# A fused attention and mixture-of-experts layer: expert products for two blocks at once, with re-laid weights

## The chip, the cores and the metric

The kernel runs on one core of one Trainium2 chip, in float32. The metric is the device time of one execution in microseconds, the median of several. A core has TensorE (PE, matrix products into PSUM), VectorE (DVE), ScalarE (ACT), GpSimd (POOL) and SyncE (SP, which here only issues DMA transfers). They run side by side and wait for each other on semaphores.

## The reference, cut to what matters

```python
x = L0_attn_x                                   # 16 sequences x 256 tokens x 128
x = x + attention(layernorm(x))                 # 16 heads of 64
x = x + ffn(layernorm(x))

def ffn(x):                                     # 4096 tokens, 160 experts, 8 of them per token
    probs = sigmoid(x @ router_w.T + expert_bias)
    top_w, top_idx = top_k(probs, 8)
    top_w = top_w / (sum(top_w) + 1e-9) * 2.5
    h1 = silu(einsum('th,eih->eti', x, w_gate))         # 128 -> 64
    routed = einsum('eti,ehi->th', h1 * combine, w_down) # 64 -> 128
    shared = silu(x @ w_gate_shared.T) @ w_down_shared.T
    return routed + shared
```

## The kernel before, in words

**Stages.** The first part (up to about 650 us) is attention, sequence by sequence. While it runs, the router picks eight experts for each token and GpSimd scatters copies of the normalized token rows into `slot_x` in HBM, sorted by expert. The rows lie in 832 blocks of 64 rows, each block of one expert. The second part takes the blocks in 104 groups of eight (`GB = 8`), numbered 0 to 103, four groups to a turn (`RING = 4`), so turn `it` holds groups `4 it` to `4 it + 3`. The third part, which overlaps the second, brings each token's eight result rows back and adds them.

**One group `n`.** SP loads its 512 rows into `xb`. TensorE transposes them (`transposes`, L631, four products), ScalarE copies them out of PSUM (`evac`, L797, into `xbT`). TensorE multiplies each block by the gate weights of its expert (`gates`, L643, eight products of 64 columns into `psS`), ScalarE applies silu (`silu`, L803, into `h_b`), TensorE multiplies by the down weights (`downs`, L654, eight products, of which four run at a time in the four quarters of the array), ScalarE copies the result out of PSUM (`outputs`, L827, two copies into `y_b`), and SP stores it in `block_y` (`store_y`, L388). TensorE's loop body is transposes of group n, gates of n - 1, downs of n - 2.

**Weights.** All experts' weights lie in `w_all` in SBUF, 192 numbers per partition and expert (64 gate, 128 down). Which expert a block has is known only at run time, so for each block one copy brings its 192 numbers from a place read from a table (`experts_of`, L272) to `w_b`, a ring of four groups. `copied_by_dve` (L99) says how many of a group's eight copies VectorE makes (`weights_of`, L1350, copies on L1355): five in groups 2 to 6 (`W_EARLY`), all eight in groups 7 to 27, four from group 28 on (`W_LATE`). ScalarE makes the others (L834). VectorE may start on group n when the downs of n - 4 are done (semaphore `y_ps`), and the gates of n wait for the copies (`w_cp`, `wa_cp`).

**Gathers.** `gather(n)` on GpSimd fetches for tile n (128 tokens, 32 tiles) eight times 128 rows from `block_y`, one indirect DMA each (L990), into `yg`, a ring of four tiles. Three things can hold a gather:

- the rows must be stored: tiles 2b and 2b + 1 need the stores of groups 0 to 24 + 4b - 1 (`sty`; all 104 for b of 14 and 15), so the first gather needs the store of group 23;
- the ring: tile n needs the first four VectorE steps of the combination of tile n - 4 (`ys_ok`, the step on L1370);
- the pace: every third gather (`PACE = 3`) waits until TensorE has transposed a certain number of groups, `min(27 + i//2, 33 + i//3, 104)` for gather i (`xt2_ps`).

VectorE combines a tile in five steps (`combine`, L1362 to L1372). Its order is written out: from turn 10 on, after the weight copies of the four groups of turn 10 + j it combines tiles `TILES_BY[j]` to `TILES_BY[j+1] - 1`, that is 0; 1, 2; 3; 4, 5; 6; and so on: tile 0 after group 43, tile 1 after group 47. Groups 28 to 35 are mixed with the last work of the router (L1426 to L1445).

**Shared expert.** In turns 9 to 24 two more products (L612, L616) of a sequence's 256 tokens stand between a turn's first two groups.

## Time and profile before

| | us |
|---|---|
| median of 3 executions | 1049.75 (1048.97 to 1050.29) |
| the profiled execution | 1048.8 |
| its span in the trace | 1047.0 |
| first gather begins | 715.4 |
| last gather begins | 1040.4 |

The groups' transposes, gates and downs run from about 656 to 950 us. All rows below give the start in us from the span's beginning and the length in us; where `x8` stands, eight instructions in a row are put together and the length is that of all. The granted TensorE clock (PEclk) is 1.00 at 2.4 GHz and 0.50 at 1.2 GHz.

### The profile page before, as it was taken

To read this page: it belongs to the slowest core of one execution; us is meant where nothing else is said; L and a number is where in the kernel's file an instruction comes from. 1 tells how busy PE (TensorE), PEld (TensorE's weight loads), DVE (VectorE), ACT (ScalarE), POOL (GpSimd) and SP (SyncE) were. 2 spreads that over 40 slices of the span, in tenths; PEclk is the share of its full clock that TensorE was granted. 3 is DMA by queue.
4 is the path that set the end of the run, shared out by engine and by line. 5 is a ranking of instruction groups with operands and counts; after the bars stand their busy time and mean duration, and the time that the engine had idled before them with its cause. 6 is when DMAs were issued, how large, how long until landed. Compare 5 with 4: busy or idle time off the path is not lost.

```text
span 1047.0 us, 30540 instructions
## 1 busy us (share of the span) xinstructions
PE 865.7 (83%) x8800; PEld 667.7 (64%) x8800; DVE 741.1 (71%) x2514; ACT 771.2 (74%) x2408; POOL 707.3 (68%) x884
## 2 busy tenths in 40 slices
PE   6999999999999999999999997898788766564000
PEld 5777777777777777777777775676566554443000
DVE  5568888888878868888888888677467555554223
ACT  6888888888888878888888887689989855565000
POOL 3235676677677766776776776635777777777775
PEclk9999999999999999999999999699999977778555
DMA  7915654444443313222222214688888766665221
GB/s 236 384 47 228 249 209 157 169 168 185 169 171 148 110 68 100 70 70 99 71 70 98 73 64 167 194 289 277 263 255 277 247 195 195 185 198 170 57 59 52
DMA packets 75993, 169.99 MB, mean 162 GB/s; under 512 B 13856, under 2 KB 24416, under 8 KB 75936
## 3 DMA queue, kind: packets, MB, share of 16 engines
q1 hardware_dynamic: 57248, 133.63, 36.1%
q0 software_dynamic: 16384, 33.59, 11.1%
q10 hardware_dynamic: 2304, 2.10, 0.6%
q8 instruction: 25, 0.41, 0.2%
q14 instruction: 32, 0.26, 0.1%
HBM read 66.50 MB, written 102.76 MB: 162 GB/s over the span
## 4 chain that ended last, share of the span: by engine, by line
PE 60%; POOL 12%; issue 9%; DVE 8%; ACT 6%; DMA 3%; ACTq 2%; DVEq 1%; POOLq 0%; SPq 0%
PE psS L454 12%; PE psO L532 11%; POOL yg L990 10%; PE psY L445 9%; PE psT L482 9%; PE psVM L445 5%; PE psA L494 5%; PE psS L643 3%; PE psT L631 2%; ACT p_sb L758 2%; DMA block_y<-y_b 2%; ACT w_b L834 1%; PE psO L654 1%; ACTq L272 1%; PE psY L654 1%
## 5 line engine op out<-in xcount | busy, mean ns | idle before, releaser
L990 POOL DMA_INDIRECT yg<-block_y,pos_u x256 | 248.2, 969 | 100.6 <-issue 74.4
L963 POOL DMA_INDIRECT slot_x<-xn_src,slot_u x240 | 244.9, 1020 | 99.3 <-issue 53.5
L758 ACT ACTIVATE p_sb<-psS,negmax 128x256 f32<-128x256 f32 x512 | 236.0, 474 | 99.6 <-DVE negmax L1314 99.2
L925 POOL TENSOR_SCALAR p_sb<-p_sb,rinv 128x256 f32<-128x256 f32 x256 | 142.8, 566 | 114.6 <-DVE rinv L1263 111.0
L1314 DVE TENSOR_REDUCE negmax<-psS 128x2 f32<-128x512 f32 x256 | 164.0, 682 | 28.2 <-PE psS L454 27.9
L454 PE MATMUL psS<-qk_sb 64*128 64x256 f32 x1024 | 145.8, 403 | 2.3 <-ACT p_sb L758 2.3
L321 ACT COPY pT_sb<-psT 128x512 f32<-128x512 f32 x256 | 140.8, 617 | 4.2 <-PE psT L482 4.2
L532 PE MATMUL psO<-pT_sb,v_sb 128*64 128x256 f32 x1024 | 138.8, 391 | 1.6 <-ACT pT_sb L321 1.1
L482 PE MATMUL psT<-ident,p_sb 128*128 128x128 f32 x1024 | 133.4, 273 | 2.3 <-POOL p_sb L925 2.3
L1355 DVE COPY w_b<-w_all 128x192 f32 x497 | 104.2, 274 | 41.9 <-issue 18.4
L643 PE MATMUL psS<-xbT,w_b 128*64 128x64 f32 x1664 | 78.2, 242 | 49.7 <-DVE w_b L1355 34.7
L482 PEld LDWEIGHTS psT<-ident,p_sb 128*128 128x128 f32 x1024 | 115.3, 141 | 3.7 <-POOL p_sb L925 2.9
L643 PEld LDWEIGHTS psS<-xbT,w_b 128*64 128x64 f32 x1664 | 64.0, 150 | 71.5 <-issue 56.1
L1362 DVE TENSOR_TENSOR yg<-yg,wE_res 128x1024 f32<-128x1024 f32 x31 | 38.0, 1226 | 99.8 <-DMA yg<-block_y,pos_u 99.8
L454 PEld LDWEIGHTS psS<-qk_sb 64*128 64x128 f32 x1024 | 88.7, 187 | 25.4 <-issue 7.7
L532 PEld LDWEIGHTS psO<-pT_sb,v_sb 128*64 128x64 f32 x1024 | 64.9, 136 | 61.3 <-issue 41.9
L758 ACT ACTIVATION_READ_ACCUMULATOR p_sb<-psS,negmax 128x1 f32 x512 | 104.0, 203 | 0.0
L834 ACT COPY w_b<-w_all 128x192 f32 x335 | 94.4, 369 | 3.0 <-issue 2.6
L631 PE MATMUL psT<-ident,xb 128*128 128x128 f32 x416 | 75.0, 308 | 18.0 <-ACT x_res L791 15.3
L494 PE MATMUL psA<-wo_sb,oT_sb 128*128 128x128 f32 x512 | 80.2, 279 | 0.6 <-DVE oT_sb L1320 0.5
L736 ACT COPY qk_sb<-psY 128x512 f32<-128x512 f32 x128 | 76.1, 595 | 3.3 <-PE psY L445 1.7
L631 PEld LDWEIGHTS psT<-ident,xb 128*128 128x128 f32 x416 | 48.6, 153 | 39.5 <-ACT x_res L791 19.2
(181 smaller groups left out, 1882.9 us busy)
## 6 DMA issues: line engine op xcount, KB each, us to landing
block_y<-zero SPq DMA_DIRECT2D x26, 1024.0 KB
xb<-slot_x SPq DMA_DIRECT2D x104, 256.0 KB
block_y<-y_b SPq DMA_DIRECT2D x96, 256.0 KB
slot_x<-zero SPq DMA_DIRECT2D x15, 1024.0 KB
w_all<-in_wgd_dram SPq DMA_DIRECT2D x16, 960.0 KB
slot_x<-zero SPq DMA_DIRECT2D x1, 11264.0 KB, 42.4
yg<-block_y,pos_u POOLq DMA_INDIRECT x256, 2.5
slot_x<-xn_src,slot_u POOLq DMA_INDIRECT x240
```

What stands on the lines that cost most here:

```text
L321: copy(pT_sb[:, (g - 3) % 2, h].rearrange("p a t -> p (a t)"), psT[:, h, :]).then_inc(s[f"pt{h}_ok"], 1)
L445: m = pe.matmul(dst, wsl[a], xsl[c], start=(n == 0), stop=(n == 2))
L454: m = pe.matmul(psS[:, h, qt * SEQ:(qt + 1) * SEQ], qk_sb[r, par, 0, qt * P:(qt + 1) * P], qk_sb[r, par, 1, :], start=True, stop=True)
L482: m = pe.transpose(psT[:, h, kt * SEQ + qt * P:kt * SEQ + (qt + 1) * P], p_sb[:, (g - 3) % 2, h, qt, kt * P:(kt + 1) * P], ident[:])
L532: m = pe.matmul(psO[h * DH:(h + 1) * DH, 0, 0:SEQ], v_sb[:, (g - 3) // 2 % 2, kt, (g - 3) % 2, h * DH:(h + 1) * DH], pT_sb[:, (g - 3) % 2, ...
L631: m = pe.transpose(psT[:, par, i * P:(i + 1) * P], xb[:, r, i, :], ident[:])
L643: m = pe.matmul(psS[half, par, cols], w_b[:, RING - 1 - r, i, 0:INTER], xbT[:, par, :, i * P // GB:(i + 1) * P // GB], start=True, stop=True)
L758: act.activation(p_sb[:, (g - 1) % 2, h, qt, :], psS[:, h, qt * SEQ:(qt + 1) * SEQ], ACT.Exp, bias=negmax[:, (g - 1) % 2, h, qt:qt + 1], s ...
L925: pool.tensor_scalar(pq, pq, rinv[:, (g - 2) % 2, k // 2, k % 2:k % 2 + 1], 1.0, ALU.mult, ALU.mult).then_inc(s["pn_ok"], 1)
L963: pool.indirect_dma_start(slot_x, bass.IndirectOffsetOnAxis(ap=slot_u[:, int(last), i, j:j + 1], axis=0), (xn2 if last else xn2_src)[:, i, ...
L990: pool.indirect_dma_start(yg[:, r, k, :], None, block_y, bass.IndirectOffsetOnAxis(ap=pos_u[:, n, k:k + 1], axis=0)).then_inc(gat_last if ...
L1314: dve.tensor_reduce(negmax[:, (g - 1) % 2, h, :], psS[:, h, :].rearrange("p (i k) -> p i k", i=TB), AX.X, ALU.max, negate=True).then_inc(s ...
```

## The change

- `w_b` has another layout. Two experts' weights are laid into one another: 64 numbers of one, 64 of the other, and so on, so that a block's 192 numbers become three runs of 64 with 64 numbers of another block between them. This holds for all groups and for both engines' copies. The partner of block i is i + 2.
- From group 28 on (`JOINT_FROM`) one gate product takes two experts' gate weights (128 columns) and two blocks' rows (128 columns). Half of its result, each expert on the other's block, is not used. One down product takes the rows of two blocks (128) and two experts' down weights (256 columns); half of that is not used either. So four gate and four down products take the place of eight and eight.
- ScalarE then picks the used quarters out: silu in two steps of 64 partitions, results in four copies of 64 partitions.
- `W_LATE` goes from 4 to 6.
- GpSimd's pace: every sixth gather waits instead of every third. What gather i then waits for is the same, `min(27 + i//2, 33 + i//3, 104)` groups, since `PACE` is 6 and the new divisor `PACE_PER` is 3.

```diff
-W_EARLY, W_LATE = 5, 4
+W_EARLY, W_LATE = 5, 6
-PACE, PACE_HEAD, PACE_FROM = 3, 27, 33
+PACE, PACE_PER, PACE_HEAD, PACE_FROM = 6, 3, 27, 33
+JOINT_FROM = 28
+JOINT = (0, 1, 4, 5)
-        w_b = sb("w_b", [P, RING, GB, INTER + D])
+        w_b = sb("w_b", [P, RING, GB // 2, 1 + D // INTER, 2, INTER])
+        def pair_of(i):
+            return i % 2 + 2 * (i // 4), i // 2 % 2
+        def weights_at(r, i):
+            c, h = pair_of(i)
+            return w_b[:, RING - 1 - r, c, :, h, :]
+        def weights_from(e):
+            return w_all[:, bass.ds(e, 1), :].rearrange("p o (k i) -> p (o k) i", i=INTER)
+                for i in JOINT if is_joint(n, share) else ():
+                    c, _ = pair_of(i)
+                    m = pe.matmul(psS[:, par, c * 2 * HB:(c + 1) * 2 * HB],
+                                  w_b[:, RING - 1 - r, c, 0].rearrange("p h i -> p (h i)"),
+                                  rows_of[:, par, i:i + 3:2], start=True, stop=True)
+                for i in (0, 2, 4, 6) if is_joint(n, share) else ():
+                    k, j = i // 2 % 2, i // 4
+                    half = slice(k * INTER, (k + 1) * INTER)
+                    m = pe.matmul(ps[k][:, 0, j * 2 * D:(j + 1) * 2 * D], hidden[half, par, j * 2 * HB:(j + 1) * 2 * HB],
+                                  w_b[half, RING - 1 - r, 2 * j:2 * j + 2, 1:, k, :], start=True, stop=True)
-                        pool.wait_ge(s["xt2_ps"], min(PACE_HEAD + i // 2, PACE_FROM + i // PACE, NGRP))
+                        pool.wait_ge(s["xt2_ps"], min(PACE_HEAD + i // 2, PACE_FROM + i // PACE_PER, NGRP))
-                    m = dve.tensor_copy(w_b[:, RING - 1 - r, i, :], w_all[:, bass.ds(e, 1), :].rearrange("p o i -> p (o i)"))
+                    m = dve.tensor_copy(weights_at(r, i), weights_from(e))
```

VectorE's program at the end of group 28's weight copies and the start of group 29's, before and after. A name is the tile written and the tile read, then the shape written; `TENSOR_LOAD blk_i` reads the table and `ISA` sets a copy's source.

```order
L1355 ISA
L1355 COPY w_b<-w_all 128x192
L1165 MAX_INDEX e_of<-slot,placed 128x8 x2
L272 TENSOR_LOAD blk_i
L1355 ISA
L1355 COPY w_b<-w_all 128x192
```

```order
L1397 ISA
L1397 COPY w_b<-w_all 128x3x64
L1207 MAX_INDEX e_of<-slot,placed 128x8 x2
L274 TENSOR_LOAD blk_i
L1397 ISA
L1397 COPY w_b<-w_all 128x3x64
```

The order of the steps is the same. A copy writes 3 runs of 64 where it wrote one of 192, and from group 28 on six such pairs of rows stand in a group where there were four.

TensorE's program for one group in the last turns, before and after.

```order
L631 MATMUL psT<-ident,xb 128x128 x4
L643 MATMUL psS<-xbT,w_b 64x64 x8
L654 MATMUL psO<-w_b,h_b 64x128
L654 MATMUL psA<-w_b,h_b 64x128
L654 MATMUL psO<-w_b,h_b 64x128
L654 MATMUL psA<-w_b,h_b 64x128
```

```order
L650 MATMUL psT<-ident,xb 128x128 x4
L663 MATMUL psS<-xbT,w_b 128x128 x4
L681 MATMUL psO<-w_b,h_b 128x256
L681 MATMUL psA<-w_b,h_b 128x256
L681 MATMUL psO<-w_b,h_b 128x256
L681 MATMUL psA<-w_b,h_b 128x256
```

Four of the eight downs before stand in the first fence. The number of products falls to half, and each writes twice as wide and twice as many partitions.

ScalarE's program for one group in the same place, before and after, up to the first weight copy.

```order
L797 COPY xbT<-psT 128x512
L803 ACTIVATE h_b<-psS 128x256
L827 COPY y_b<-psO 128x2x128
L827 COPY y_b<-psA 128x2x128
L272 TENSOR_LOAD blk_i
L834 ISA
L834 COPY w_b<-w_all 128x192
```

```order
L828 COPY xbT<-psT 128x512
L837 ACTIVATE h_b<-psS 64x256 x2
L866 COPY y_b<-psO 64x2x128 x2
L866 COPY y_b<-psA 64x2x128 x2
L274 TENSOR_LOAD blk_i
L876 ISA
L876 COPY w_b<-w_all 128x3x64
```

Silu and the results take six instructions where they took three, each as long per partition as before on half of the partitions.

## Rows read from the trace of the kernel before

**Rows 1.** The gathers' line: number, shortest/median/longest in ns, first and last start

```profile
L990 POOL DMA_INDIRECT yg<-block_y,pos_u x256: 943/947/1761, 715.4 to 1040.4; - x128
  DMA block_y<-y_b: 24.7, 7
```

**Rows 2.** GpSimd in order of time: gathers 0, 32 and 40

```profile
715.39 1.11 POOL L990 DMA_INDIRECT yg<-block_y,pos_u  x1 [22.87 <-DMA block_y<-y_b]
...
755.82 0.95 POOL L990 DMA_INDIRECT yg<-block_y,pos_u  x1 [0.30 <-issue]
...
766.04 1.43 POOL L990 DMA_INDIRECT yg<-block_y,pos_u  x1 [0.30 <-PE psT L631]
```

**Rows 3.** VectorE in order of time: combinations of tile 0 and tile 1

```profile
752.23 1.21 DVE L1362 TENSOR_TENSOR yg<-yg,wE_res 128x1024 f32<-128x1024 f32 x1
...
754.66 0.29 DVE L1370 TENSOR_TENSOR acc<-yg 128x128 f32<-128x128 f32 x1
...
764.89 0.29 DVE L1370 TENSOR_TENSOR acc<-yg 128x128 f32<-128x128 f32 x1
```

**Rows 4.** TensorE in order of time: one round of its loop (downs: first of 16)

```profile
708.44 0.66 PE L631 MATMUL psT<-ident,xb 128*128 128x128 f32 x4
709.03 0.69 PE L643 MATMUL psS<-xbT,w_b 128*64 128x64 f32 x16
709.64 0.32 PE L654 MATMUL psO<-w_b,h_b 64*64 64x128 f32 x1
...
710.24 0.66 PE L631 MATMUL psT<-ident,xb 128*128 128x128 f32 x4
```

**Rows 5.** VectorE in order of time: weight copies of groups 7-10, one later, 27, 34

```profile
673.40 6.88 DVE L1355 COPY w_b<-w_all 128x192 f32 x32 [1.13 <-issue]
...
697.05 1.44 DVE L1355 COPY w_b<-w_all 128x192 f32 x8 [0.32 <-issue]
...
712.18 1.44 DVE L1355 COPY w_b<-w_all 128x192 f32 x8 [0.33 <-PE psVM L654]
...
729.29 0.77 DVE L1355 COPY w_b<-w_all 128x192 f32 x4 [0.54 <-DVE blk_i L1245]
```

**Rows 6.** VectorE's groups by shape: count, busy us, mean ns, idle before

```profile
L1355 DVE COPY w_b<-w_all 128x192 f32 x497 | 104.2, 274 | 41.9 <-issue 18.4 <-PE psA L654 11.6 <-PE psVM L654 9.5
...
L1029 DVE CAST xnT_hi<-xn 128x256 fp32r<-128x256 f32 x16 | 4.6, 286 | 0.0
...
L1029 DVE CAST xnT_hi<-psO 128x256 fp32r<-128x256 f32 x1 | 0.4, 424 | 0.1
```

**Rows 7.** TensorE in order of time, in the attention part

```profile
400.64 0.61 PE L494 MATMUL psA<-wo_sb,oT_sb 128*128 128x128 f32 x4
401.09 0.30 PE L575 MATMUL psVM<-mask,tri 128*128 128x160 bf16 x2
...
401.53 1.14 PE L454 MATMUL psS<-qk_sb 64*128 64x256 f32 x8
402.59 1.08 PE L532 MATMUL psO<-pT_sb,v_sb 128*64 128x256 f32 x8
```

**Rows 8.** ScalarE in order of time: one round of its loop

```profile
763.21 0.58 ACT L797 COPY xbT<-psT 128x512 f32<-128x512 f32 x1
...
763.96 0.38 ACT L827 COPY y_b<-psY 128x256 f32<-128x256 f32 x1
...
764.48 1.14 ACT L834 COPY w_b<-w_all 128x192 f32 x4
765.49 0.62 ACT L797 COPY xbT<-psT 128x512 f32<-128x512 f32 x1
```

**Rows 9.** TensorE in order of time: transposes of group 36

```profile
733.03 0.66 PE L631 MATMUL psT<-ident,xb 128*128 128x128 f32 x4
```

**Rows 10.** Three stretches: busy us of each engine, PEclk, DMA share, GB/s

```profile
682.00:712.00 30.00, 29.57 (x598) 22.72 (x594) 23.27 (x122) 25.09 (x66) 8.09 (x9) 1.00 0.91 294
755.00:771.00 16.00, 12.03 (x212) 8.71 (x208) 11.47 (x35) 15.60 (x54) 12.34 (x13) 1.00 0.86 266
840.00:950.00 110.00, 72.38 (x1084) 53.98 (x1084) 62.78 (x188) 67.78 (x230) 83.67 (x87) 0.76 0.66 199
```

More of the change, by code:

```diff
@@ L640, in gates, with downs @@
                 wait(pe, s["h_ok"], n - 1)
-                for i in TILES:
+                for i in JOINT if is_joint(n, share) else ():
[3 more added lines that the diff above has]
+                                  rows_of[:, par, i:i + 3:2], start=True, stop=True)
+                for i in () if is_joint(n, share) else TILES:
                     half, cols = hidden_place(i)
-                    m = pe.matmul(psS[half, par, cols], w_b[:, RING - 1 - r, i, 0:INTER],
+                    m = pe.matmul(psS[half, par, cols], weights_at(r, i)[:, 0],
                                   xbT[:, par, :, i * P // GB:(i + 1) * P // GB], start=True, stop=True)
                 m.then_inc(s["g_ps"], 1)
-            def downs(r, n):
+            def downs(r, n, share=True):
                 par = r % 2
@@ L651, in downs @@
                 wait_apart(pe, s["h_ok"], n + 1)
-                for i in TILES:
+                for i in (0, 2, 4, 6) if is_joint(n, share) else ():
[3 more added lines that the diff above has]
+                                  w_b[half, RING - 1 - r, 2 * j:2 * j + 2, 1:, k, :], start=True, stop=True)
+                for i in () if is_joint(n, share) else TILES:
                     half, cols = hidden_place(i)
                     m = pe.matmul(ps[i // 2 % 2][i % 2 * HB:(i % 2 + 1) * HB, 0, i // 4 * D:(i // 4 + 1) * D],
-                                  hidden[half, par, cols], w_b[half, RING - 1 - r, i, INTER:], start=True, stop=True)
+                                  hidden[half, par, cols], weights_at(r, i)[half, 1:], start=True, stop=True)
                 m.then_inc(s["y_ps"], 1)
@@ L697, in experts @@
                         pe.wait_ge(s["x1_ok"], B)
-                    downs((r - 2) % RING, n - 2)
+                    downs((r - 2) % RING, n - 2, share)
             pe.wait_ge(s["pt0_ok"], NSTEP)
@@ L797, in evac, with silu @@
                 act.copy(xbT[:, par].rearrange("p a t -> p (a t)"), psT[:, par, :]).then_inc(s["xt2_ok"], 1)
-            def silu(r, n):
+            def silu(r, n, share=True):
                 par = r % 2
@@ L802, in silu @@
                 wait(act, s["y_ps"], n - 1)
-                act.activation(h_b[:, par].rearrange("p k t -> p (k t)"), psS[:, par, 0:GB // 2 * HB],
-                               ACT.Silu).then_inc(s["h_ok"], 1)
+                for h in range(2) if is_joint(n, share) else ():
+                    half = slice(h * INTER, (h + 1) * INTER)
+                    m = act.activation(h_b[half, par], psS[half, par, :].rearrange("p (k h t) -> p k h t", h=2, t=HB)[:, :, h, :],
+                                       ACT.Silu)
+                if not is_joint(n, share):
+                    m = act.activation(h_b[:, par].rearrange("p k t -> p (k t)"), psS[:, par, 0:GB // 2 * HB], ACT.Silu)
+                m.then_inc(s["h_ok"], 1)
             def stored(r, n, back):
@@ L825, in outputs @@
                 y = y_at(r, is_wide(n) if isinstance(n, int) else wide)
-                for k in range(2):
+                for k, h in [(k, h) for k in range(2) for h in range(2)] if is_joint(n, share) else []:
+                    half = slice(h * HB, (h + 1) * HB)
+                    m = act.copy(y[half, k::2, :], ((psY, psVM), (psO, psA))[par][k][half, 0, :].rearrange(
+                        "p (a h d) -> p a h d", h=2, d=D)[:, :, h, :])
+                for k in () if is_joint(n, share) else range(2):
                     m = act.copy(y[:, k::2, :], ((psY, psVM), (psO, psA))[par][k][:, 0, 0:RW // 2 * D].rearrange("p (a d) -> p a d", d=D))
@@ L853, in experts @@
                         exponentials(B)
-                    silu((r - 1) % RING, n - 1)
+                    silu((r - 1) % RING, n - 1, share)
                     if r == 0 and chunk is not None:
```

9 lines of the change are left out of this document (6 added, 3 removed).

## The prediction, made before the changed kernel ran

> **What bounds the kernel now.** I read the gathers' own line first. All 256 run from 715.4 to 1040.4 us, and the wait for stored rows is 24.7 us, nearly all of it (22.87) ahead of the first one [rows 1, 2]. Gathers 0 to 32 take 755.82 - 715.39 = 40.43 us, 1.26 each; at that pitch 255 steps are 322 us of the 325.0 seen, and the rest are gathers that last longer than 0.95. So GpSimd is never held once it has begun: the end is the first gather's start plus a full queue, and 6.6 us of tail (1047.0 - 1040.4). So I ask of each part of the change whether it moves gather 0, or opens a gap in the queue.
>
> Gather 0 waits for group 23's store. Its downs begin at 709.64 and the gather follows at 715.39, 5.75 us later [rows 4, 2]. Groups come there every 710.24 - 708.44 = 1.80 us, and TensorE does this without a gap: transposes 0.59, gates 0.61, downs 0.60 [rows 4], 29.57 of 30 us busy [rows 10]. VectorE needs 1.44 us for a group's eight copies [rows 5], so it keeps up.
>
> Where can a gap open? At the ring. Gather 32 (tile 4) needs the sum on L1370 of tile 0, which ends at 754.66 + 0.29 = 754.95; the gather before ends at 755.82 - 0.30 = 755.52. The slack is **0.57 us** [rows 2, 3]. Gather 40 needs tile 1's, at 765.18, against 765.74: 0.56 us again. These sums stand behind the weight copies of groups 43 and 47 in VectorE's order. Hence the groups up to 47 have no room, though later VectorE waits for gathers and the groups have tens of us to spare.
>
> **The copies' new form.** This touches all groups, not only those from 28 on. A copy's pitch is now 1.44 / 8 = 0.18 us [rows 5]. The trace shows two rates of VectorE: the same cast of 256 numbers takes 286 ns out of SBUF and 424 ns out of PSUM, 0.54 ns more per number [rows 6]. The copies, SBUF to SBUF, go at the fast rate. All the fast rows have a single run on both sides; no row writes three runs. So the price of the new form lies between 0 and 192 x 0.54 = 0.104 us a copy (a gain is excluded: the amount moved is the same). I take the upper end, since one unbroken run is all that the fast rows have in common, and this is lost. A copy then has a pitch of 0.284 us.
>
> The Trainium skill, in "VectorE: DVE Perf Modes", section "What auto-detection actually checks", says that a one-source copy in SBUF takes the two-port rate when the outermost dimensions of source and destination are both even or equal. Here the source is one run of 192 and the destination 3 runs, so by that rule the fast rate goes; if the engine saw 3 runs on both sides it would stay, which would give the first rival's time.
>
> **Groups 7 to 27.** Before, VectorE starts on group 7 at 673.40 and 32 copies take 6.88 us, 0.215 each: there the sequencer's table reads show. With 0.284 on the engine I count these as hidden, so a group costs 8 x 0.284 = 2.27 us, above TensorE's 1.80: VectorE becomes the bound. (If the extra 0.035 stays in sight, a group costs 2.55.) Ahead of it, groups 5 and 6 have ten copies with no idle time behind them, 1.04 us; groups 2 to 4 end in waits, which hide theirs. Group 7 starts at 674.44, group 24 is ready at 674.44 + 18 x 2.27 = 715.3, and its gates stood at 709.03. Gather 0 moves by **6.3 us**.
>
> **Groups 28 to 34.** Group 27 is ready at 674.44 + 21 x 2.27 = 722.1; before, at 712.18 + 1.44 = 713.6. From there to group 34's copies (729.29 + 0.77 = 730.1) the router's last work fills VectorE, 16.4 us. Each of the seven groups now has six copies for four, 6 x 0.284 - 4 x 0.18 = 0.98 us more, so 16.4 + 6.9 = 23.3, and group 34 is ready at 745.4. ScalarE's cover for those two copies is given up there; that is 0.57 of the 0.98.
>
> **TensorE's products.** Both new forms stand in the attention rows, with equal shapes. 128x128 products: four instructions take 401.09 - 400.64 = 0.45 us, so the gates' eight (two per product) take 0.90 instead of 0.61. The 64-row products of 256 columns, alternating between the two halves of the array as the new downs do: eight take 402.59 - 401.53 = 1.06 instead of 0.60 [rows 7, 4]. A round is 0.59 + 0.90 + 1.06 = **2.55 us** for 1.80. Half the products does not mean less work: as many or more columns stream, half of the results unused.
>
> **ScalarE.** A round is now 765.49 - 763.21 = 2.28 us: evac and silu 0.75, two results 0.52, four weight copies 1.01 [rows 8]. The change adds two results (0.52) and a silu (about 0.26) and removes two copies (0.50): 2.56 us. Around 755 to 771 ScalarE is busy 15.60 of 16 us [rows 10], so it was the bound and rounds grow by 0.28 at least, by 2.55 - 1.80 = 0.75 at most.
>
> **Up to tile 0's sum.** Group 36's transposes follow on group 34's gates and group 33's downs: 745.4 + 0.90 + 1.06 = 747.4, before 733.03 [rows 9]. From them to tile 0's combination was 752.23 - 733.03 = 19.2 us. Add five rounds at 0.28 (that stretch already took 3 us a round), a slower gates and downs at its end (0.29 + 0.46) and group 43's copies (0.98): 22.3, so 769.7, and the sum 2.72 later at 772.4. Gather 32 would be free at 755.52 + 6.3 = 761.8, so it waits 10.6 us. With the first gather's shift, 16.9 us.
>
> **Tile 1.** The step from sum to sum was 765.18 - 754.95 = 10.2 us. Four rounds add between 4 x 0.28 and 4 x 0.75; I take 2.2. Gathers 32 to 39 need 10.2, so gather 40 waits another **2.2 us**. Later a turn at 12.4 us stands against the 15.2 that its 1.5 tiles take in gathers, so the groups gain on the queue and the waits end.
>
> **GpSimd's pace.** The threshold stays, half of the waits go. Before, the gap at every gather is 0.30, waited or not [rows 2]: nothing gained. In the new schedule gather 30 needs group 41's transposes, which come near 765 where it is due near 761; this lies inside the 10.6 us that gather 32 waits anyway.
>
> **Sum.** 16.9 + 2.2 = 19.1 us on the profiled execution's 1048.8, so 1067.9; the median lies 0.95 above it: **1069 us**. Within this case the range is 1061 to 1077: down if stores land sooner on a queue less crowded, or rounds cost less; up by 21 x 0.28 = 6 us if table reads stay in sight.
>
> **Rivals.**
>
> *The copies keep their rate.* For: same bytes. Then gather 0 stays. Groups 28 to 34 cost two copies more at 0.215, 7 x 0.43 = 3.0 us; behind them 1.4 + 0.75 + 0.43; less 0.56 slack is 5.0, and tile 1 adds 2.2: 7.2, so 1057. Its own range is 1051 to 1061. Chance 0.15.
>
> *Faster: the long gathers go.* A median gather and its gap take 0.947 + 0.30 = 1.25 us, 255 of them 318.8; 325.0 are seen, so 6.2 us go into long ones of up to 1.76 [rows 1], while VectorE copies weights. If those copies lock GpSimd out and no longer do, the end comes 6.2 us sooner. It decides only if tile 0's sum comes at most 0.56 us later than now against gather 0, which needs the rounds above to be wrong: 1043.6. Against: gather 40's long one (1.43) begins in a combination, not in a copy. Chance 0.04. The Trainium skill, "SBUF — State Buffer", section "Who interferes with whom", has such a lock between two-port copies and GpSimd; the trace's long gathers don't side with it.
>
> *The added work is covered.* If DMA waits, not engines, set groups 28 to 47, nothing shows: 1050. Against: ScalarE's 15.60 of 16 us. Chance 0.05.
>
> *A standing deficit.* If TensorE's clock stays at its lower level, as its mean of 0.76 from 840 to 950 allows in part [rows 10], a turn nears 4 x 5.1 = 20 us against 15.2 and each of 16 turns adds 5: over 1100. Against: it was low where TensorE had least to do. Chance 0.04.
>
> **How the numbers follow.** Forecast 0.72, rivals 0.15, 0.04, 0.05, 0.04. The range 1055 to 1077 leaves out the ends of the first two and the last three, about 0.2. A measurement of this kernel tells apart about 0.2%: faster 0.04, same 0.05, slower 0.91.
>
> **What would show it.** The copies' mean rises from 274 ns to about 378. Gather 0 begins near 721.7, gather 32 waits some 10 us for VectorE's sum, gather 40 about 2, and none later by more than 1. TensorE's new gates take 0.90 and downs 1.06 us at full clock. Copies at 274 ns, or gathers without a gap at the ring, would make the prediction wrong.

## The result, and the profile after

| | before | after |
|---|---|---|
| median of 8 executions each, taken together | 1048.89 us | 1069.92 us |
| the profiled execution | 1048.8 | 1073.2 |
| its span | 1047.0 | 1071.3 |
| gather 0 begins | 715.39 | 716.55 |
| gather 32 begins | 755.82 | 772.55 |
| gather 40 begins | 766.04 | 786.42 |
| last gather begins | 1040.4 | 1064.6 |

The ratio is 1.0197, 95% interval 1.0185 to 1.0209. The prediction said 1069, with 1055 to 1077 as its range.

The end is still the gathers' queue: the last one begins 24.2 us later, and so does the end (24.3). The gathers' line of the changed kernel, for [rows 1]: count, shortest/median/longest in ns, and what ended the idle time before them, with how often.

```profile
L1032 POOL DMA_INDIRECT yg<-block_y,pos_u x256: 942/947/2042, 716.5 to 1064.6; - x128
...
  DMA block_y<-yg: 23.6, 1
  PE psT L650: 12.4, 4
  DVE acc L1412: 9.2, 2
```

GpSimd in order of time, for [rows 2]: gather 0, the three gathers that waited longest for the pace, then gathers 32 and 40.

```profile
716.55 0.99 POOL L1032 DMA_INDIRECT yg<-block_y,pos_u  x1 [23.60 <-DMA block_y<-yg]
...
743.04 0.95 POOL L1032 DMA_INDIRECT yg<-block_y,pos_u  x1 [4.21 <-PE psT L650]
...
754.29 0.95 POOL L1032 DMA_INDIRECT yg<-block_y,pos_u  x1 [4.05 <-PE psT L650]
...
765.29 0.95 POOL L1032 DMA_INDIRECT yg<-block_y,pos_u  x1 [3.80 <-PE psT L650]
...
772.55 0.94 POOL L1032 DMA_INDIRECT yg<-block_y,pos_u  x1 [5.06 <-DVE acc L1412]
...
786.42 0.94 POOL L1032 DMA_INDIRECT yg<-block_y,pos_u  x1 [4.16 <-DVE acc L1412]
```

So the 24.2 us stand in four places: gather 0 comes 1.2 us later; gathers 0 to 32 take 56.0 us for 40.43 (15.6 more); 32 to 40 take 13.87 for 10.22 (3.65 more); from gather 40 to the last, without one wait, it is 278.15 for 274.33 (3.8 more). The last of these was in no term of the prediction. (The medians differ by 21.0 us only; the changed kernel's profiled execution lies 3.3 us above its own median.)

VectorE in order of time, for [rows 3, 5]: the copies of groups 7 to 27 and group 28's six in one block, group 34's copies, the combination of tile 0 with its sum, the sum of tile 1.

```profile
673.35 45.33 DVE L1397 COPY w_b<-w_all 128x192 f32 x174 [0.60 <-issue]
...
739.27 1.65 DVE L1397 COPY w_b<-w_all 128x192 f32 x6 [1.00 <-DVE blk_i L1287]
...
769.55 1.22 DVE L1404 TENSOR_TENSOR yg<-yg,wE_res 128x1024 f32<-128x1024 f32 x1
...
771.99 0.29 DVE L1412 TENSOR_TENSOR acc<-yg 128x128 f32<-128x128 f32 x1
...
785.86 0.29 DVE L1412 TENSOR_TENSOR acc<-yg 128x128 f32<-128x128 f32 x1
```

174 copies in 45.33 us are 0.26 each, with no idle stretch of 0.15 us or more among them: VectorE is the bound there, at 2.08 us a group. Group 34 is ready at 740.9 (before 730.1), and tile 0's combination follows 28.6 us behind it (before 22.2).

The line of all copies, for [rows 6], with their mean of 344 ns (before 274):

```profile
L1397 DVE COPY w_b<-w_all 128x192 f32 x649 | 176.0, 344 | 43.7 <-issue 18.8
```

TensorE in order of time, for [rows 4]: transposes, gates, the first of the downs, the next transposes, at full clock.

```profile
742.12 0.66 PE L650 MATMUL psT<-ident,xb 128*128 128x128 f32 x4
742.61 1.06 PE L663 MATMUL psS<-xbT,w_b 128*128 128x128 f32 x8
743.59 0.48 PE L681 MATMUL psO<-w_b,h_b 64*128 64x256 f32 x1
...
744.66 0.66 PE L650 MATMUL psT<-ident,xb 128*128 128x128 f32 x4
```

744.66 - 742.12 = 2.54 us, where the prediction had 2.55 (transposes 0.49, gates 0.98, downs 1.07 for 0.59, 0.90, 1.06). But most rounds are longer, and ScalarE says why. Its rows for one round, for [rows 8]: evacuation, silu, results, weight copies, next evacuation.

```profile
759.23 0.59 ACT L828 COPY xbT<-psT 128x512 f32<-128x512 f32 x1
759.71 0.77 ACT L837 ACTIVATE h_b<-psS 64x256 f32<-64x256 f32 x2
760.50 0.75 ACT L866 COPY y_b<-psO 64x256 f32<-64x256 f32 x2
761.26 0.74 ACT L866 COPY y_b<-psA 64x256 f32<-64x256 f32 x2
762.03 0.60 ACT L876 COPY w_b<-w_all 128x192 f32 x2
762.66 0.59 ACT L828 COPY xbT<-psT 128x512 f32<-128x512 f32 x1
```

A round is 3.43 us without an idle stretch: 0.48 + 0.79 + 1.53 + 0.63. It was 2.28. Four rounds and a part of the shared expert (0.28) are 14.0, and 785.86 - 771.99 = 13.9 is just that turn. From 840 to 950 ScalarE is busy 106 of 110 us (before 67.8), TensorE's mean clock is 1.00 (before 0.76) [rows 10]. The columns are those of rows 10 (PE, PEld, DVE, ACT, POOL):

```profile
840.00:950.00 110.00, 91.32 (x676) 69.88 (x675) 87.85 (x256) 106.27 (x292) 84.43 (x84) 1.00 0.72 217
```

### The profile page after: what moved, and what is told of

It reads as the page before. It is cut to its first block, busy times and chain, and to the rows that moved or that the text cites. A ratio compares the mean times of both kernels' runs of the same rounds, so it can differ in the third digit from the quotient of the medians.

```text
span 1071.3 us, 28336 instructions
## 1 busy us (share of the span) xinstructions
PE 915.0 (85%) x7584; PEld 710.1 (66%) x7584; DVE 810.7 (76%) x2666; ACT 842.4 (79%) x2484; POOL 708.6 (66%) x884
## 4 chain that ended last, share of the span: by engine, by line
PE 55%; ACT 14%; issue 11%; DVE 8%; POOL 7%; ACTq 2%; DMA 1%; DVEq 1%; SPq 0%; POOLq 0%
PE psS L472 11%; PE psO L550 10%; PE psT L500 8%; PE psY L463 8%; POOL yg L1032 5%; PE psA L512 4%; PE psVM L463 4%; ACT y_b L866 3%; PE psS L663 3%; ACT xbT L828 3%; ACT h_b L837 3%; ACT p_sb L789 2%; ACT w_b L876 2%; DVE w_b L1397 2%; ACTq L274 2%
## 5 line engine op out<-in xcount | busy, mean ns | idle before, releaser
L1032 POOL DMA_INDIRECT yg<-block_y,pos_u x256 | 251.5, 982 | 121.1 <-issue 75.0
L1397 DVE COPY w_b<-w_all 128x192 f32 x649 | 176.0, 344 | 43.7 <-issue 18.8
L1356 DVE TENSOR_REDUCE negmax<-psS 128x2 f32<-128x512 f32 x256 | 163.9, 681 | 28.6 <-PE psS L472 28.0
L663 PE MATMUL psS<-xbT,w_b 128*128 128x128 f32 x608 | 85.0, 284 | 20.5 <-ACT xbT L828 14.7
L663 PEld LDWEIGHTS psS<-xbT,w_b 128*128 128x128 f32 x608 | 75.6, 195 | 27.9 <-ACT w_b L876 13.2
L650 PE MATMUL psT<-ident,xb 128*128 128x128 f32 x416 | 70.5, 294 | 25.4 <-ACT x_res L822 23.1
L650 PEld LDWEIGHTS psT<-ident,xb 128*128 128x128 f32 x416 | 45.6, 145 | 57.4 <-ACT x_res L822 29.5
L781 ACT ACTIVATE p_sb<-p_sb,rinv 128x256 f32<-128x256 f32 x128 | 71.4, 558 | 0.0
```

What stands on the lines that cost most here:

```text
L663: m = pe.matmul(psS[:, par, c * 2 * HB:(c + 1) * 2 * HB], w_b[:, RING - 1 - r, c, 0].rearrange("p h i -> p (h i)"), rows_of[:, par, i:i + ...
L1032: pool.indirect_dma_start(yg[:, r, k, :], None, block_y, bass.IndirectOffsetOnAxis(ap=pos_u[:, n, k:k + 1], axis=0)).then_inc(gat_last if ...
L1356: dve.tensor_reduce(negmax[:, (g - 1) % 2, h, :], psS[:, h, :].rearrange("p (i k) -> p i k", i=TB), AX.X, ALU.max, negate=True).then_inc(s ...
L1397: m = dve.tensor_copy(weights_at(r, i), weights_from(e))
```

## The experiments

Each ratio is against runs of the kernel before on the same chip, with its 95% interval. The gathers' columns are from each kernel's profiled execution: the first, the 32nd and 40th; the time from the 40th to the last; and "long", the sum of what gathers of over 1 us last beyond 0.947. Each such column is one execution, and e3's lies 4.3 us above the median of its runs, so differences of a few us between columns are read with care. The edits below are cut to the lines that matter; e1, e2, e6, e11 and e12 are edits of the kernel before, the others of the changed kernel.

| | ratio | gather 0 | 0 to 32 | 32 to 40 | 40 to last | long |
|---|---|---|---|---|---|---|
| before | 1 | 715.4 | 40.4 | 10.2 | 274.3 | 5.6 |
| after | 1.0197 (1.0185 to 1.0209) | 716.6 | 56.0 | 13.9 | 278.2 | 9.1 |
| e1 layout alone | 1.0031 (1.0010 to 1.0052) | 715.2 | 42.3 | 12.1 | 275.1 | 6.4 |
| e2 six copies alone | 1.0087 (1.0053 to 1.0122) | 716.1 | 44.5 | 11.8 | 278.7 | 9.9 |
| e3 after, separate products | 1.0086 (1.0054 to 1.0117) | 718.6 | 48.4 | 11.5 | 276.2 | 8.2 |
| e4 after, old layout | 1.0165 (1.0132 to 1.0198) | 716.5 | 52.5 | 13.9 | 276.9 | 7.9 |
| e5 after, TensorE's part only | 1.0135 (1.0101 to 1.0169) | 714.6 | 51.8 | 11.0 | 280.4 | 11.8 |
| e6 before, four results | 1.0096 (1.0061 to 1.0130) | 713.8 | 49.3 | 13.8 | 276.4 | 7.3 |
| e7 after, looser pace | 1.0175 (1.0146 to 1.0204) | 717.4 | 55.2 | 13.9 | 277.9 | 8.8 |
| e8 after, four copies | 1.0413 (1.0379 to 1.0447) | 716.8 | 58.4 | 16.9 | 295.1 | 4.0 |
| e9 after, copies in two parts | 1.0442 (1.0410 to 1.0474) | 733.9 | 59.7 | 13.9 | 280.7 | 11.2 |
| e10 after, ScalarE's part only | 1.0215 (1.0188 to 1.0241) | 713.0 | 55.3 | 14.2 | 278.9 | 10.1 |
| e11 before, four multiplies | 0.9985 (0.9960 to 1.0009) | 715.8 | 40.5 | 10.1 | 274.4 | 5.4 |
| e12 before, six copies later | 1.0035 (1.0018 to 1.0052) | 714.1 | 40.7 | 11.3 | 278.8 | 11.8 |

Gather 0 itself moves by some us from one execution to the next where the code ahead of it is the same (716.6, 718.6, 717.4, 713.0 for after, e3, e7, e10), so a single value of that column tells no more than that.

### e1: the layout alone

```diff
-        w_b = sb("w_b", [P, RING, GB, INTER + D])
+        w_b = sb("w_b", [P, RING, GB // 2, 1 + D // INTER, 2, INTER])
-                    m = dve.tensor_copy(w_b[:, RING - 1 - r, i, :], w_all[:, bass.ds(e, 1), :].rearrange("p o i -> p (o i)"))
+                    m = dve.tensor_copy(weights_at(r, i), weights_from(e))
```

> The kernel before with only the new layout of w_b, so that each weight copy writes three runs of 64. Theory of the copies' form: VectorE's copy has a pitch of 0.26 us for 0.18, VectorE bounds groups 7 to 27 at 2.08 us each, gather 0 moves by about 1 us; group 27 is ready some 3.4 us later, groups 28 to 34 add 7 x 4 x 0.08 = 2.2 us, less the slack of 0.57: gather 32 moves by about 5 us and the time is 1054 us (1051 to 1056). Rival (a copy in three runs costs what one run does, and the longer mean in the changed kernel comes from contention with the other engines): copies stay at 274 ns mean and the time within 0.2% of 1048.9.

Measured: a ratio of 1.0031, some 3 us; the copies' mean is 344 ns, as in the changed kernel. The rival falls: three runs cost what they cost whatever else runs. The time lies in the range given, but by another sum: gather 0 did not move, gather 32 (a wait of 2.6 us) came 1.7 us later and not 5, and gather 40 waited 2.4 us more, which I had not foreseen. Its turn is 12.1 us for 10.2, and at its start, at 757.24, ScalarE's copy of results stands idle for 1.50 us until a store of `y_b` is done; before has no such wait there. e3 has one of 1.63 us at 765.45 and e2 one of 1.16 at 758.83. No run took this wait away.

### e2: six copies alone

```diff
-W_EARLY, W_LATE = 5, 4
+W_EARLY, W_LATE = 5, 6
```

> The kernel before with only six of eight weight copies on VectorE from group 28 on. Theory of VectorE's stretch: gather 0 stays; groups 28 to 34 get 14 more copies at 0.215, 3.0 us, less the slack of 0.57 at gather 32: 2.4 us, 1051.3 us. ScalarE's round falls by 0.50. Rival (ScalarE is the bound and two copies less on it shorten the rounds to tile 0's sum by more than VectorE's stretch grows): gather 32 does not wait, and the time stays within 0.2% of 1048.9.

Measured: 1.0087, 9 us for the 2.4 expected. From group 27's last copy to group 34's the stretch is 23.7 us for 16.4, where 14 more copies at 0.215 give 19.4. The copies of the seven groups last 9.6 us for 5.9, about as worked out. The other 3.6 us are idle time of VectorE, for the most part put down to issue: ahead of group 28's copies (0.16 before) and group 31's (0.76 before) it reads

```profile
716.39 1.29 DVE L1396 COPY w_b<-w_all 128x192 f32 x6 [1.49 <-issue]
...
725.07 1.20 DVE L1396 COPY w_b<-w_all 128x192 f32 x6 [1.31 <-issue]
```

Two more reads of the table stand ahead of each group's first copy, which fits, but no run took them apart. More than half of the miss is not in the groups at all: the queue behind gather 40 takes 4.4 us more, all of it in long gathers (9.9 for 5.6).

### e3: the changed kernel with separate products

```diff
-            return n >= JOINT_FROM if isinstance(n, int) else share
+            return False
```

> The changed kernel with one product per block again everywhere, and with that one silu and two copies of results: layout, six copies and the other pace stay. Theory (the rest comes from ScalarE's round, 3.43 us in the changed kernel, against about 1.85 here): group 34 still comes some 11 us late, but the rounds behind it are back to 2.0 to 2.6 us, so gather 32 moves by about 8 us and gather 40 does not wait: 1057 us (1054 to 1060), so that products and results together cost 13 us. Rival (the stretch on VectorE up to group 34 is all of it): 1066 to 1070. Four waits for the pace would stay if they were a cost of their own (12.4 us in the changed kernel); I expect under 6 us of them.

Measured: 1.0086, or 1058 on before's 1048.9. So the products together with ScalarE's share of them cost 1.1 points of the 1.97, some 12 us, and the rest belongs to layout, six copies and pace. The stretch on VectorE alone does not give the time. e1 and e2 add up to 1.2 points where this kernel, which has both edits and the other pace, shows 0.9: with intervals of 0.2 to 0.35 that is no clear difference, and one may cover a part of the other.

### e4: the changed kernel with the old layout

```diff
-        w_b = sb("w_b", [P, RING, GB // 2, 1 + D // INTER, 2, INTER])
+        w_b = sb("w_b", [P, RING, GB, INTER + D])
-            c, h = pair_of(i)
-            return w_b[:, RING - 1 - r, c, :, h, :]
+            return w_b[:, RING - 1 - r, i, :]
-                                  w_b[:, RING - 1 - r, c, 0].rearrange("p h i -> p (h i)"),
+                                  w_b[:, RING - 1 - r, i, 0:2 * INTER],
```

> The changed kernel with the layout of before, so that each weight copy is one run of 192 again; the joint gates then read 128 columns in a row of which 64 are not the other block's, so their second half is computed from other weights, in the same time. Theory: copies back to a pitch of 0.18 us, group 34 ready some 6 us earlier, gather 0 back by 1 us; ScalarE's round only falls from 3.43 to about 3.3, so behind group 34 nothing else changes: about 7 us less than the changed kernel, 1063 us (1060 to 1065). Rival (ScalarE's round alone decides, and VectorE's stretch is hidden behind it): 1068 to 1070.

Measured: 1.0165, or 1066, between the two stories' ranges. It is 3.4 us below the changed kernel, but the intervals overlap; together with e1 (3.3 us, clear of noise) the layout is worth some 3 us, not 7. The copies' mean is back at 275 ns. A group's copies come sooner, but behind group 34 ScalarE's rounds take most of it back.

### e5: TensorE's part only

```diff
-                for h in range(2) if is_joint(n, share) else ():
+                for h in ():
-                if not is_joint(n, share):
+                if True:
-                for k, h in [(k, h) for k in range(2) for h in range(2)] if is_joint(n, share) else []:
+                for k, h in []:
-                for k in () if is_joint(n, share) else range(2):
+                for k in range(2):
```

> The changed kernel with its joint products on TensorE, but with one silu and two copies of results on ScalarE as before: parts of the results are then taken from columns that belong to the other block, so the output is other than the reference's, while TensorE does all that it does in the changed kernel. Theory (ScalarE sets the rounds behind group 34, 3.43 us each in the changed kernel, of which the second silu is 0.50 and the two further copies 0.98): ScalarE's round falls to about 1.95 and TensorE's 2.55 becomes the bound; some seven rounds lie ahead of tile 0's sum, so gather 32 comes about 6 us sooner than in the changed kernel and gather 40 about 9: 1061 us (1059 to 1063). Rival (TensorE's products set the rounds already): 1068 to 1070.

Measured: 1.0135, or 1063 on before's 1048.9, 6.5 us less than the changed kernel. The step from gather 32 to 40 is back at 11.0 for 13.9. Gather 32 begins at 766.4, 6.2 us sooner than in the changed kernel (4.2 against gather 0), and gather 40 9.0 sooner, as expected. ScalarE now waits for downs in each round and the rounds are 2.5 to 3.2 us, not a steady 2.55. Behind gather 40 the queue is 2.2 us longer, in long gathers.

### e6: four copies of results in the kernel before

```diff
-                for k in range(2):
-                    m = act.copy(y[:, k::2, :], ((psY, psVM), (psO, psA))[par][k][:, 0, 0:RW // 2 * D].rearrange("p (a d) -> p a d", d=D))
+                late = n >= JOINT_FROM if isinstance(n, int) else share
+                for k, h in [(k, h) for k in range(2) for h in range(2)] if late else []:
+                    half = slice(h * HB, (h + 1) * HB)
+                    m = act.copy(y[half, k::2, :], ((psY, psVM), (psO, psA))[par][k][half, 0, 0:RW // 2 * D].rearrange("p (a d) -> p a d", d=D))
+                for k in () if late else range(2):
+                    m = act.copy(y[:, k::2, :], ((psY, psVM), (psO, psA))[par][k][:, 0, 0:RW // 2 * D].rearrange("p (a d) -> p a d", d=D))
```

> The kernel before with one edit: from group 28 on a group's results leave PSUM in four copies of 64 rows each, 256 numbers in one unbroken run, instead of two of 128 rows. In the changed kernel such a copy reads two runs of 128 with a gap and has a pitch of 0.375 us, where the copies before have 0.27. Theory A (the half height costs it: 64 rows follow one another without overlap): pitch 0.375 here too, a round gains 4 x 0.375 - 2 x 0.26 = 0.98 us, seven rounds ahead of tile 0's sum, less what ScalarE idles there: gather 32 moves by 4 to 5 us and the time is about 1056. Theory B (the gap in PSUM costs it): pitch 0.27, a round gains 0.5 us, and the time is 1051 to 1053.

Measured: 1.0096, 10 us for two more instructions on ScalarE per group, where theory A had 7; gather 32 moved by 7.3 us. One round of e6:

```profile
758.01 1.11 ACT L874 COPY w_b<-w_all 128x192 f32 x4
759.14 0.59 ACT L827 COPY xbT<-psT 128x512 f32<-128x512 f32 x1
759.63 0.39 ACT L839 ACTIVATE h_b<-psS 128x256 f32<-128x256 f32 x1
759.90 0.74 ACT L865 COPY y_b<-psO 64x256 f32<-64x256 f32 x2
760.65 0.75 ACT L865 COPY y_b<-psA 64x256 f32<-64x256 f32 x2
761.42 1.11 ACT L874 COPY w_b<-w_all 128x192 f32 x4
```

Four results take 1.52 us, a pitch of 0.38, though they read unbroken runs: the gap in PSUM is not the reason, theory B falls. The round is 3.41, and the turn (13.8) and gather 40's wait (4.1) are those of the changed kernel, with TensorE's old products.

### e7: a looser pace

```diff
-PACE, PACE_PER, PACE_HEAD, PACE_FROM = 6, 3, 27, 33
+PACE, PACE_PER, PACE_HEAD, PACE_FROM = 6, 3, 21, 27
```

> The changed kernel with GpSimd's pace looser by six groups (head 21 for 27, start 27 for 33), so that the four waits for transposes, 12.4 us in all, are gone or small. Theory (they lie inside the wait for tile 0's sum, which only grows by as much): within 0.3% of the changed kernel, 1067 to 1072, with a wait of 13 to 18 us at gather 32. Rival (gathers that start earlier collide with loads and stores and slow the groups): 1073 or more. Rival (the pace is a cost of its own): about 1058.

Measured: 1.0175, its interval overlapping the changed kernel's. The waits for transposes are gone and gather 32 begins where it did (772.55):

```profile
772.56 0.94 POOL L1032 DMA_INDIRECT yg<-block_y,pos_u  x1 [15.42 <-DVE acc L1412]
```

The row's wait of 5.06 in the changed kernel was only what the pace had left of the real one.

### e8: the changed kernel with four copies on VectorE

```diff
-W_EARLY, W_LATE = 5, 6
+W_EARLY, W_LATE = 5, 4
```

> The changed kernel with four of eight weight copies on VectorE, the other four on ScalarE as before. Theory (ScalarE is the bound behind group 34): its round grows from 3.43 by 2 x 0.31 to 4.05 us, a turn of four groups takes 16.5 us, and 1.5 tiles of gathers take 15.2: VectorE's stretch up to group 34 gets shorter by some 5 us, but every one of the later turns adds 1 us or more, so waits for sums appear all along the queue: 1080 us (1074 to 1088). Rival (VectorE's stretch is the larger cost and ScalarE has room): faster than the changed kernel, 1060 to 1066.

Measured: 1.0413, 1092 on before's base, above the range given. ScalarE's round is 3.93 us (the copies have a pitch of 0.28, not 0.31). Waits for sums stand at gathers 64, 88, 112, 136, 160 and 184, every third tile, 22 us in all beyond the usual 0.30; two of them:

```profile
825.98 0.94 POOL L1032 DMA_INDIRECT yg<-block_y,pos_u  x1 [4.14 <-DVE acc L1412]
...
859.86 0.95 POOL L1032 DMA_INDIRECT yg<-block_y,pos_u  x1 [4.15 <-DVE acc L1412]
```

I had the deficit but the turn too small: two turns take 33.9 us (859.86 - 825.98) for 24 gathers that need 30.0, where eight rounds and two shared experts' parts make only 32.0. The trace has the rest: in each of the two turns ScalarE stands idle for 0.97 us ahead of a copy of results (at 838.77 and 855.71) until the downs are done. So moving the two copies to VectorE was right once the results came in four pieces: without it the change costs twice as much.

### e9: each weight copy in two instructions

```diff
-                    m = dve.tensor_copy(weights_at(r, i), weights_from(e))
+                    dve.tensor_copy(weights_at(r, i)[:, 0:1], weights_from(e)[:, 0:1])
+                    m = dve.tensor_copy(weights_at(r, i)[:, 1:3], weights_from(e)[:, 1:3])
```

> The changed kernel with each of VectorE's weight copies made in two instructions: the gates' part, one run of 64, and the downs' part, two runs of 64. A copy of 192 numbers in three runs lasts 0.35 us and six have a pitch of 0.26; in one run it lasts 0.26 with a pitch of 0.18, so 0.10 us of a copy is the lost rate, 0.5 ns per number. Theory (an odd number of runs against one loses the rate, an even number on both sides keeps it): the instruction of two runs of 64 lasts 0.035 us longer than the one of 64, a pair has a pitch of 2 x 0.08 + 128 x 0.52 / 1000 + 64 x 0.52 / 1000 = 0.26 us, as the one copy did. Rival (only a single unbroken run has the rate): the two differ by about 0.10 us and a pair takes 0.33. Either way the time is that of the changed kernel or some us more, 1070 to 1078, since reads of the table and instructions per group do not fall.

The two shapes by themselves (busy us, mean ns, idle before):

```profile
L1398 DVE COPY w_b<-w_all 128x128 f32 x649 | 156.4, 244 | 2.3 <-issue 2.2
L1397 DVE COPY w_b<-w_all 128x64 f32 x649 | 135.8, 210 | 85.3 <-issue 55.4 <-PE psA L681 20.2 <-PE psVM L681 8.8
```

Two runs of 64 last 0.034 us longer than one: the theory on the rate holds. The time was badly missed (1.0442, from two executions): eight pairs take 2.1 us, but mostly 0.5 to 1.1 us of idle time, put down to issue, stand ahead of each group (groups come every 3.07 us on average from 675.88 to 709.63, gather 0 at 733.9). That is 0.19 on average for each of sixteen instructions whose address is read at run time, near the 0.215 of [rows 5], though within a group they come 0.13 apart. It fits that what is paid is issue, which the slow copies of the changed kernel hide and these don't; the profile's "issue" doesn't tell which of the sequencer's steps it is.

### e10: ScalarE's part only

```diff
-                for i in JOINT if is_joint(n, share) else ():
+                for i in ():
-                for i in () if is_joint(n, share) else TILES:
+                for i in TILES:
-                for i in (0, 2, 4, 6) if is_joint(n, share) else ():
+                for i in ():
-                for i in () if is_joint(n, share) else TILES:
+                for i in TILES:
```

> The changed kernel with one product per block on TensorE as before, while ScalarE keeps what the change gives it: two silus of 64 rows and four copies of results of 64 rows, now out of unbroken columns. Layout, six copies and pace stay. Between the changed kernel (1070) and the same without both (1059.1) this run gives ScalarE's share alone, as TensorE's share alone gave 1066.8. Theory (the two lie in one loop, downs, results, weight copies, evacuation, gates, downs, in which ScalarE's 3.43 us per group is the longer leg): 1067 us (1065 to 1070), rounds of 3.43 us at 755 to 765, so the shares do not add up. Rival (ScalarE has room and waits for TensorE): 1060 to 1063.

Measured: 1.0215, or 1071, just above the range given and the same as the changed kernel within both intervals; ScalarE's rounds are 3.4 to 3.7 us. Against e3, ScalarE's part alone costs 1.3 points, TensorE's alone (e5) 0.5, both together 1.1, each uncertain by some 0.3 to 0.5. They lie in one loop, and ScalarE's leg is the longer: with ScalarE's part in place, TensorE's wider products add nothing that can be told.

### e11: the combination's multiply in four

```diff
-                dve.tensor_tensor(yg[:, r], yg[:, r], w, ALU.mult).then_inc(s["yw_ok"], 1)
+                for k in range(0, TOPK, 2):
+                    m = dve.tensor_tensor(yg[:, r, k:k + 2], yg[:, r, k:k + 2], w[:, k:k + 2], ALU.mult)
+                m.then_inc(s["yw_ok"], 1)
```

> The kernel before with the combination's multiply of 1024 numbers cut into four of 256, nothing else. In its trace 11 gathers last 1.06 to 1.76 us for 0.95, 4.8 us in all, and each of them begins 0.3 to 1.0 us after a combination's multiply (L1362, 1.21 us) and ends 2.04 us after that multiply's start, as if its work could begin only when the multiply is over. Theory (a running multiply holds the gather off, for as long as one instruction lasts): the long gathers shrink to at most 1.3 us and their sum from 4.8 to under 2 us: 1046 us or 3 us less than before. Rival (the hold lasts over the whole chain of multiply and adds, as long as before): sum unchanged, time unchanged or 0.2 us longer.

Measured: 0.9985, no difference that can be told. The mechanism shows, the gain doesn't: the longest gather falls from 1761 to 1427 ns, but 40 gathers are over 1 us instead of 19, and the sum stays (5.4 for 5.6). Gathers that meet the four multiplies end 1.24, 1.58, 1.91 or 2.25 us behind the first one's start, in steps of 0.335, one multiply. VectorE and GpSimd, two engines' rows, each from its own answer:

```profile
797.24 1.42 DVE L1363 TENSOR_TENSOR yg<-yg,wE_res 128x256 f32<-128x256 f32 x4
```

```profile
798.78 1.42 POOL L990 DMA_INDIRECT yg<-block_y,pos_u  x1 [0.30 <-issue]
```

That gather begins in the add of 512 that follows (798.69, 0.69) and ends 0.82 us behind its end. So each instruction holds a gather until it is over. (Of the 11 long gathers that I had counted in before, ten meet a multiply; the eleventh, gather 0 with 1.11 us, meets none.)

### e12: six copies from group 35 on

```diff
-W_EARLY, W_LATE = 5, 4
+W_EARLY, W_LATE = 5, 6
-            return W_EARLY if n < ACT_EARLY else GB if n < ACT_LATE else W_LATE
+            return W_EARLY if n < ACT_EARLY else GB if n < ACT_LATE else 4 if n < 35 else W_LATE
```

> The kernel before with six of eight weight copies on VectorE only from group 35 on, while groups 28 to 34 keep four. With six from group 28 on the time rose by 0.87%, 9 us, and group 34's copies came 8.6 us later. Theory (all of that is VectorE's stretch up to group 34, where the router's last work stands between the copies, and behind it the two copies less on ScalarE are a gain): gather 32 and gather 40 do not wait, but GpSimd's queue sets the end and gives nothing back either: within 0.3% of before. Rival (the six copies hurt behind group 34 too, because they push the combinations back): 1052 us or more, with a wait at gather 40.

Measured: 1.0035 (1.0018 to 1.0052), at the edge of what I had called the same. The theory on the groups holds: no gather waited for a sum, and tile 0's sum comes at 752.46 where it was 754.66. What it cost is neither story: the queue behind gather 40 is 4.5 us longer, and long gathers sum to 11.8, 9.9 of it behind gather 40 (before 5.1). One of them, with the multiply that held it:

```profile
853.21 1.21 DVE L1362 TENSOR_TENSOR yg<-yg,wE_res 128x1024 f32<-128x1024 f32 x1
```

```profile
853.34 1.90 POOL L990 DMA_INDIRECT yg<-block_y,pos_u  x1 [0.30 <-issue]
```

## Why the prediction came out, point by point

The median was 1069.9 for 1069, but so close a hit is luck: two errors cancelled, and the two profiled executions differ by more than the medians do. Profiled, the changed kernel took 1073.2 for 1067.9 predicted; that execution lies 3.3 us above its own median.

In the prediction's terms, gather 32 came at 772.55 for 772.4, out of two errors of equal size. Group 34 was ready 4.5 us sooner than predicted (740.9 for 745.4), since VectorE's copies and the start of group 7 were priced too high; and from there to tile 0's combination it took 4.3 us longer (28.6 for 24.3), since ScalarE's round was priced too low. What was left over against the predicted 1067.9 is gather 40's wait (3.65 for 2.2) and 3.8 us of longer gathers, for which the sum had nothing.

- **The copies' form.** Right in kind, 344 ns mean for 378, a pitch of 0.26 for 0.284. The price is 0.08 us a copy, four fifths of the upper bound I took. e1 shows that the form alone does it. The Trainium skill, "VectorE: DVE Perf Modes", section "What auto-detection actually checks", gave the condition: outermost dimensions of source and destination both even or equal. The traces agree: e9's two runs keep the rate (0.034 us for 64 numbers more), three runs against one of 192 lose it.
- **Gather 0: predicted +6.3, measured +1.2.** Two errors. Groups 7 to 27 came every 2.08 us, not 2.27 (VectorE did become the bound, at 0.26 a copy; 18 groups make 3.4 us of it). And group 7 started at 673.35, not at 674.44: the ten extra-long copies of groups 5 and 6, which I had counted in full since no idle time stands behind them, did not move it. The 0.6 left over is less than gather 0 moves between executions.
- **VectorE's stretch to group 34: right.** Group 27 was ready at about 717.0 and group 34 at 740.9, 23.9 us for 23.3 predicted.
- **TensorE's round: right, and not the point.** 2.54 for 2.55.
- **ScalarE's round: the step that failed.** "The change adds two results (0.52) and a silu (about 0.26) and removes two copies (0.50): 2.56 us." It was 3.43. I priced the added instructions at the pitch of those of before, 0.26, at which each starts before its forerunner ends. Those of 64 rows have 0.38 to 0.40, and so do the two that were there already: results 1.53 for 1.04, silus 0.79 for 0.53, weight copies 0.63 for 0.51. Together that is the 0.87 missing. e10 and e6 show that this alone gives the turn of 13.9 us for 12.4 and gather 40's 3.65 for 2.2; e5 shows that TensorE alone does not.
- **Tile 0's sum: the same step.** From group 34's copies to the combination it took 28.6 us, for 22.2 before and 769.7 - 745.4 = 24.3 predicted. Five rounds with 0.87 missing in each are 4.35 us, about the 4.3 that the prediction was short. The other way to count, 15.6 us behind gather 0 for 10.6, adds nothing: gather 32 waits for the ring, so gather 0's 5.1 us of error are made up there.
- **The pace: right.** Its waits of 12.4 us lie inside the ring's; e7 took them away and the time stayed.
- **No waits behind tile 1: right,** and e8 shows how near it was: at a turn of 17 us instead of 14 the deficit stands and costs some 22 us more (1.0413 for 1.0197).
- **Not foreseen: 3.8 us of longer gathers.** I had given long gathers a chance of shrinking and none of growing. In every kernel but e8, which waits, the time from gather 40 to the last, less what the long gathers within it last beyond 0.947, lies within 268.7 to 269.5 us. So what those stretches differ in is only the long gathers.

**What makes a gather long.** Of the "long" sum, 4.7 of 5.6 us in before and all 9.1 in after are gathers that meet the combination's multiply. In every run, a gather that begins 0.05 to 1.1 us after a multiply of 1024 ends 2.02 to 2.05 us after the multiply's start, whenever it began, 0.82 behind the multiply's end; gather 40 before (766.04, 1.43 [rows 2]) is one, its multiply began at 765.43. The add of 512 does the same where a gather begins inside it (all nine in e11). A gather that begins clearly ahead of the multiply, or in its last 0.1 us, lasts 0.95. Within 0.05 us of its start it goes either way: in after, two that begin 0.006 us ahead of it last 2.04, another that begins 0.026 behind it 0.94. The prediction's argument that gather 40 "begins in a combination, not in a copy" was thus the right observation, and I drew nothing from it.

The Trainium skill, "SBUF — State Buffer", section "Who interferes with whom", says that a VectorE instruction with two SBUF inputs contends with a GpSimd instruction that reads SBUF, that such contention is an exclusive lock, and that the order of issue decides who is blocked. The trace agrees: multiply and adds have two inputs there, the gather reads its row numbers, and the one that begins later is the one held.

That section of the Trainium skill also says that the two-port copies lock GpSimd out. This shows too, in gathers longer by 0.07 to 0.08 us on average that end 0.82 us behind a weight copy: 3 to 8 over 1 us in before, e2, e4, e6, e11 and e12 (fast copies), none in the kernels with the slow copies of 192 (after, e1, e3, e5, e7, e8, e10). So the prediction's remark that the long gathers don't side with that lock held for nearly all of the time, 4.7 us, but not for eight gathers and 0.7 us. None of them lasted over 1.05 us, for a copy itself is over after 0.26.

**Why neighbouring instructions of 64 rows do not overlap on ScalarE.** It is neither the gap in PSUM (e6) nor the height alone: a lone one of 64 rows on x_res is followed after 0.28 us by the next. The traces show a pattern that fits all of it, the change of the first row. Call an instruction a changer if it reads from PSUM (or SBUF) at another first row than the last ScalarE instruction that read there, or writes to SBUF at another first row than the last one before it. From 735 to 960 us of the changed kernel, 442 of the 443 changers begin 0.011 to 0.026 us behind their forerunner's end (one later still), and all 141 others begin 0.09 to 0.11 ahead of it. In e6 it is 320 changers, every one behind, and 335 others ahead (3 more came after a wait). The pattern covers 128 rows too: the evacuation, which begins 0.37 us behind the last weight copy where it was 0.25 before and in e3, is a changer, because the last copy of results read PSUM from row 64 on. It was read off the traces afterwards; no run changed only the order, say by putting all instructions on the lower rows side by side, which by this pattern would have fewer changers.

**What stays open.** What in ScalarE makes it so; how much of e2's stretch belongs to table reads and how much to waits for downs; and whether the store that ScalarE waits for in e1, e2 and e3 is what makes their turns 11.5 to 12.1 us.

## What to carry to other kernels

Price an added instruction by its pitch among its neighbours in the new order, and count what it does to the pitch of those that were there; on ScalarE, splitting a copy into two halves of the rows more than doubled its cost (0.52 to 1.5 us for two), and by the pattern above what costs is each change of the first row. Before widening products on TensorE to save their number, look at who must pick the results out: here TensorE's own loss was covered, and the picking out was the bound. A schedule of two engines that hold each other up is sensitive to phase: the same work, ordered so that VectorE's long two-input instructions begin just ahead of a gather, costs up to 1.1 us each time.

## What the runs showed of the hardware that I had not expected

- A pair of ScalarE instructions on 64 rows each takes 0.75 us, one on 128 rows has a pitch of 0.26 (e6, same numbers per row). What loses the overlap goes with a change of the first row: 442 of 443 such instructions in the changed kernel begin 0.011 to 0.026 us behind their forerunner's end, all 141 others ahead of it.
- A GpSimd gather is held until the running VectorE multiply or add ends, then needs another 0.82 us: up to 2.04 us for 0.95 (after, longest 2042 ns), and in steps of 0.335 us when the multiply is cut in four (e11).
- VectorE's weight copies with an address read at run time came on average one in 0.19 us (e9, short ones) and 0.215 us ([rows 5]), idle time ahead of a group included, though within a group they can stand 0.13 apart; 16 short ones a group cost 1.0 us more than 8 long ones (3.07 for 2.08).
